# Where four groups' shared feed-forward and routed rows stand in the order of a cross-attention and mixture-of-experts kernel

## What was changed

Group 1's feed-forward moves from around group 4's rows to behind group 4's prefix sums; group 0's, which stood ahead of everything, is now the one around group 4's rows, with both halves of its up products ahead of the turns and its down products between them. Group 4's `low` stands ahead of group 0's additions on VectorE. Group 6's feed-forward moves from behind the tiles to ahead of them, so that only group 7's stays in `LATE`. The statistics and the scaling of group 4's normalization move up in VectorE's list.

```diff
-            return {4: (1,), 5: (2,), 6: (3,), 7: (4, 5)}[g]
-        LATE = (6, 7)
+            return {4: (0, 1), 5: (2,), 6: (3,), 7: (4, 5, 6)}[g]
+        LATE = (7,)
 ...
 # TensorE
                 prefix(3)
-                ups(pe, 0, 0)
-                ups(pe, 0, 1)
-                downs(pe, 0, 0)
-                downs(pe, 0, 1)
                 for g in range(HALF, NG):
                     this, *more = ffns(g)
                     ups(pe, this, 0)
+                    if g == HALF:
+                        ups(pe, this, 1)
+                        turnx(g, 0)
+                        downs(pe, this, 0)
+                        turnx(g, 1)
+                        downs(pe, this, 1)
+                        router(g)
+                        prefix(g)
+                    else:
                         turnx(g, 0)
 ...
 # ScalarE
+                guess(4)
                 weigh(3)
-                guess(4)
                 normed(4)
                 guess(5)
-                nc.scalar.preload_act_table_set("gelu_and_others")
-                for h in range(2):
-                    for f in range(KS):
-                        gelu(act, 0, h, f)
-                high(4)
 ...
                     gelu(act, this, 0, 1)
+                    if g == HALF:
+                        gelu(act, this, 1, 0)
+                        gelu(act, this, 1, 1)
+                        high(g)
+                        outx(g, 0)
+                        outx(g, 1)
 ...
                     weigh(g)
                     if g + 1 < NG:
                         normed(g + 1)
+                        if more:
+                            nc.scalar.preload_act_table_set("gelu_and_others")
+                        for n in more:
+                            for h in range(2):
+                                for f in range(KS):
+                                    gelu(act, n, h, f)
                         high(g + 1)
 ...
 # VectorE
+                stats(4, 1)
+                variance(4, 0, J)
                 logits(3)
                 best(3)
                 which(3)
-                stats(4, 1)
+                scaling(4, 0, J, TH, 1.0)
                 assign(3)
                 weigh(3)
-                variance(4, 0, J)
                 stats(5, 1)
-                scaling(4, 0, J, TH, 1.0)
                 stats(6, 1)
                 stats(7, 1)
                 variance(5, J, TH)
-                scaling(5, J, TH, TH, 1.0)
-                for h in range(2):
-                    for f in range(KS):
-                        geglu(dve, 0, h, f)
-                for h in range(2):
-                    addffn(dve, 0, h)
                 for g in range(HALF, NG):
                     this, *more = ffns(g)
-                    low(g)
                     if g > HALF:
+                        low(g)
                         weights(experts(g - 1)[2:])
                     for h in range(2):
                         for f in range(KS):
                             geglu(dve, this, h, f)
+                    if g == HALF:
+                        low(g)
+                        addffn(dve, this, 0)
+                        scaling(5, J, TH, TH, 1.0)
+                        addffn(dve, this, 1)
                     logits(g)
 ...
                     weights(experts(g)[:2])
+                    if g + 1 < NG:
+                        for n in more:
+                            for h in range(2):
+                                for f in range(KS):
+                                    geglu(dve, n, h, f)
+                            for h in range(2):
+                                addffn(dve, n, h)
```

More of the change, by code:

```diff
@@ L659, in _ @@
                     ups(pe, this, 0)
[L660 to L669, removed]
+                    if g == HALF:
[7 more added lines that the diff above has]
+                    else:
+                        turnx(g, 0)
+                        upg(pe, this, 1, 0)
+                        upa(pe, this, 1, 0)
+                        turnx(g, 1)
+                        upg(pe, this, 1, 1)
+                        upa(pe, this, 1, 1)
+                        router(g)
+                        downs(pe, this, 0)
+                        prefix(g)
+                        downs(pe, this, 1)
                     if g == NG - 1:
@@ L907, in _ @@
                 outx(3, 1)
+                guess(4)
                 weigh(3)
-                guess(4)
                 normed(4)
                 guess(5)
-                nc.scalar.preload_act_table_set("gelu_and_others")
-                for h in range(2):
-                    for f in range(KS):
-                        gelu(act, 0, h, f)
-                high(4)
                 for g in range(HALF, NG):
                     this, *more = ffns(g)
-                    if g > HALF:
-                        nc.scalar.preload_act_table_set("gelu_and_others")
+                    nc.scalar.preload_act_table_set("gelu_and_others")
                     gelu(act, this, 0, 0)
                     gelu(act, this, 0, 1)
[L923 to L926, removed]
+                    if g == HALF:
[4 more added lines that the diff above has]
+                        outx(g, 1)
+                    else:
+                        outx(g, 0)
+                        gelu(act, this, 1, 0)
+                        outx(g, 1)
+                        gelu(act, this, 1, 1)
                     weights(experts(g)[:2])
@@ L1372, in _ @@
                     which(g)
-                    addffn(dve, this, 0)
+                    if g > HALF:
+                        addffn(dve, this, 0)
                     assign(g)
                     weigh(g)
-                    addffn(dve, this, 1)
+                    if g > HALF:
+                        addffn(dve, this, 1)
                     weights(experts(g)[:2])
+                    if g + 1 < NG:
[5 more added lines that the diff above has]
+                                addffn(dve, n, h)
                 table()
```

## The program it belongs to

```python
x = x + birwkv(layernorm(x), ctx, ctx, w, u)     # x: 128 x 64 x 128
h = layernorm(x)                                  # 8192 tokens x 128
ys = geglu(h @ Ws1 + bs1) @ Ws2 + bs2             # shared, hidden size 256
val, idx = top_k((h @ Wr + br) / 1.5, 2)          # 12 experts, 2 for each token
yr = sum over the two of softmax(val) * (geglu(h @ We1[e] + be1[e]) @ We2[e] + be2[e])   # hidden 384
out = x + ys + yr
```

## Where the time went without the edit

| | |
|---|---|
| median of 3 runs | 553.21 us (551.95 to 555.98) |
| the profiled execution's own time | 555.71 us |
| its span in the profile | 554.0 us |
| granted TensorE clock, mean | 0.878 |
| busy: TensorE / VectorE | 423.5 / 418.9 us |
| busy: GpSimd / ScalarE | 324.6 / 312.3 us |
| 128 scatters of rows (L1529) | 131.7 us, 1029 ns each |
| 140 scatters of expert outputs (L1538) | 158.0 us, 1129 ns each |
| 8 loads of expert outputs at the end | 1024 KB each, 11.9 us to landing (median) |

### Profiler output for the unedited kernel

The page is one execution under the profiler, slowest core; times in us unless marked ns, Lnnn a source line. Parts: engine busy times, 40 slices in busy tenths (PEclk is TensorE's granted clock), DMA queues, the critical chain, the costliest instruction groups (busy, mean ns, idle before and its releaser), DMA issues.

```text
span 554.0 us, 15409 instructions
## 1 busy us (share of the span) xinstructions
PE 423.5 (76%) x4714; PEld 345.5 (62%) x4714; DVE 418.9 (76%) x1120; ACT 312.3 (56%) x571; POOL 324.6 (59%) x314
## 2 busy tenths in 40 slices
PE   6698316956449737585399999999999999998950
PEld 2198316845226525253288888889888888987640
DVE  6789797867966847576177878778787887877497
ACT  3963778534266938560066666666666666765300
POOL 5502203777775677777227668586765866657270
PEclk9978857768679987797799999999999999999965
DMA  8960010621512644519336454544533334211599
GB/s 217 277 152 1 2 38 17 186 91 55 178 53 73 201 137 132 174 50 154 60 64 102 84 86 90 98 87 79 91 73 80 83 74 84 50 36 39 213 406 293
DMA packets 111549, 61.77 MB, mean 112 GB/s; under 512 B 63475, under 2 KB 104657, under 8 KB 110448
## 3 DMA queue, kind: packets, MB, share of 16 engines
q1 hardware_dynamic: 102896, 43.85, 33.3%
q0 software_dynamic: 8576, 16.93, 10.6%
HBM read 24.53 MB, written 23.63 MB: 87 GB/s over the span
## 4 chain that ended last, share of the span: by engine, by line
PE 44%; POOL 8%; issue 5%; DVE 4%; DMA 2%; ACT 2%; SPq 0%; ACTq 0%; DVEq 0%
POOL sorted_rows L1529 8%; PE p_cy L715 5%; PE p_cy L714 5%; PE p_cy L716 4%; PE p_nd L697 3%; PE p_ga L699 3%; PE p_ga L697 3%; PE p_nd L699 3%; PE p_nd L698 3%; PE p_ga L698 3%; PE p_cy L697 2%; DMA sorted_rows<-rows,slot 2%; DVE acc L387 2%; PE p_cy L717 2%; PE p_cy L698 1%
## 5 line engine op out<-in xcount | busy, mean ns | idle before, releaser
L1538 POOL DMA_INDIRECT expert_out<-dens,ct x140 | 158.0, 1129 | 89.1 <-DVE dens L1398 53.4
L1529 POOL DMA_INDIRECT sorted_rows<-rows,slot x128 | 131.7, 1029 | 71.2 <-issue 46.0
L957 ACT ACTIVATE xn<-p_nd,vcol 128x256 f32<-128x256 f32 (+1 forms) x150 | 69.0, 460 | 60.8 <-PE p_nd L699 58.8
L1419 DVE SCALAR_TENSOR_TENSOR ex<-p_ga,vup,xn 128x256 f32<-128x256 f32 (+1 forms) x150 | 68.8, 466 | 39.1 <-ACT xn L957 23.7
L715 PE MATMUL p_cy<-region,rows 128*128 x420 | 82.1, 221 | 0.0
L716 PE MATMUL p_cy<-region,rows 128*128 x420 | 81.5, 219 | 0.0
L714 PE MATMUL p_cy<-region,rows 128*128 x420 | 80.2, 220 | 1.6 <-DVE dens L1398 1.4
L1408 DVE SCALAR_TENSOR_TENSOR rows<-ex,rows 128x768 f16<-128x768 f32 (+1 forms) x75 | 67.9, 905 | 7.0 <-ACT rows L947 2.5
L947 ACT ACTIVATE rows<-ex 128x768 f16<-128x768 f32 (+1 forms) x75 | 59.4, 792 | 0.8 <-DVE ex L1419 0.8
L573 PE MATMUL p_xT<-identh,rows 128*128 128x128 f16 x128 | 14.7, 285 | 51.9 <-DVE rows L1105 46.4
L957 ACT ACTIVATE xn<-p_cy,vcol 128x256 f32<-128x256 f32 (+1 forms) x75 | 34.5, 460 | 33.5 <-PE p_cy L699 32.0
(11 more groups left out here) (339 smaller groups left out, 1267.6 us busy)
## 6 DMA issues: line engine op xcount, KB each, us to landing
region<-expert_out SPq DMA_DIRECT2D x8, 1024.0 KB, 11.9
acc<-in_x_dram SPq DMA_DIRECT2D x8, 512.0 KB, 6.8
ct<-in_ctx_dram SPq DMA_DIRECT2D x8, 512.0 KB, 7.3
rows<-rows SPq DMA_DIRECT2D x8, 512.0 KB, 4.2
out_dram<-acc SPq DMA_DIRECT2D x8, 512.0 KB, 5.1
wst<-in_L_ffn_We_dram SPq DMA_DIRECT2D x6, 384.0 KB, 4.3
region<-in_L_ffn_We_dram SPq DMA_DIRECT2D x6, 384.0 KB, 4.2
expert_out<-dens,ct POOLq DMA_INDIRECT x140, 2.7
```

What stands on the lines that cost most here:

```text
L957: nc.scalar.activation(tgl[:, k, 0:size(c)], p_tg[k][:, 0:size(c)], ACT.Gelu, scale=DOWN, bias=vcol[:, bass.ds(e * (2 * KR) + KR + k, 1)]) ...
L1419: nc.vector.scalar_tensor_tensor(thid[:, c % R, k, 0:size(c)], p_ta[k][:, 0:size(c)], vup[:, bass.ds(e * (2 * KR) + k, 1)], tgl[:, k, 0:si ...
L1529: pool.indirect_dma_start(out=sorted_d, out_offset=bass.IndirectOffsetOnAxis(ap=slot[:, k, j, m:m + 1], axis=0), in_=rows[:, k, j, m, :], ...
L1538: pool.indirect_dma_start(out=y_d, out_offset=bass.IndirectOffsetOnAxis(ap=tmeta[:, c, h, 1:2].bitcast(U32), axis=0), in_=tyo[:, c % R, h, ...
```

## Measured

New time over old: 0.9969, so close to no change.

The changed kernel takes 553.47 us (median of 20 runs, 551.68 to 557.96). The kernel before, timed beside it, takes 555.74 us (median of 20 runs, among them the three that stand ahead of the prediction, whose own median was 553.21). The ratio is 0.9969, 95% interval 0.9956 to 0.9983: 0.31% faster, about 1.7 us, where 3 us (0.54%) had been forecast. The time lies 0.5 us above the range.

The account below looks back on a forecast made before the run. GpSimd, whose row scatters the expert tiles wait for, was taken to bound the kernel around the change. From 553.2 us, 2 us off ahead of the tiles and 1 us at the end gave 550.2 us, range 546.5 to 553.

Parts of the forecast that it names:

- Group 4's rows would reach their first scatter 2.8 us earlier: Ahead of group 4's scatters: rows' second half starts some 4 us earlier, about 2.8 us left after group 0's down products.
- Group 5's rows would be late and GpSimd would wait 0.8 us: Between groups 4 and 5: group 1's feed-forward delays group 5's last weight to about 201.3; GpSimd waits, leaving 2 us.
- Group 6's feed-forward would fit the idle time ahead of the tiles: On TensorE before the first tile: about 9.8 us of group 6's work fits 9.62 us of idle.
- At the end 1 us would come from group 6's work being gone: After the tiles: TensorE and 4.4 us of VectorE freed, but DMA engines busy throughout; 1 us counted.
- The sum was taken from 553.2 us: Whole kernel: 553.2 us before, minus 2 and minus 1, gives 550.2 us.
- The strongest way to the other side: Group 5's rows several us after GpSimd is free, first tile pushed back by group 6's products: together 556 us.

## Review

### Why the prediction was wrong

The direction was right, the size was not, and the time lies outside the range. The measured outcome is 0.31% (0.17 to 0.44%) faster, about 1.7 us, where 3 us were forecast. The main cause is TensorE's clock: thinning out TensorE's work around group 4's rows left it at 1.2 GHz for part of the products ahead of the router, which took 6.91 us instead of 5.35 at full speed, so that group 4's rows reached their first scatter 1.1 us earlier and not 2.8. With TensorE kept busy there by 44 matmuls that nobody reads, the same kernel took 550.58 us, ratio 0.9929 (0.9905 to 0.9954), about 4 us less than the kernel before.

**Group 4's rows would reach their first scatter 2.8 us earlier: the step that failed.** The step allowed 1.2 us for group 0's down products ahead of the router and nothing for a lower clock. Its first part held: VectorE's instruction that makes the remainder of the rows starts 3.7 us earlier (4 us forecast), counted from the last addition of the recurrence that mixes the tokens, which stands ahead of all that is changed (26.1 us behind it before, 22.4 after). But the first scatter follows that addition after 37.7 us instead of 38.8, a gain of 1.1: 2.6 us are lost behind the remainder, not 1.2. In the kernel before, TensorE had the products of two groups back to back here and was granted 0.84 of full speed from 157 to 176 us and 1.00 from 176 to 182 us. After the change it waited 6.2 us for the gelus, worked 4 us, waited 2.34 us for the remainder, and was granted 0.73 and 0.72. Eight transposes took 1.04 us instead of 0.61 and a group of four of the instructions of group 0's down products 1.17 instead of 0.66, in TensorE's list ahead of the router. With the gaps filled the granted clock was 1.00, the products from the first transpose to the router took 1.6 us less, and the scatter followed after 34.6 us. Another 1.3 us of this came from group 0's up products, which the kernel before, too, had begun at half clock; that part is a gain beyond the forecast and no loss of the change. The Trainium skill, in "TensorE: Matmul & The Clock Gate", section "HAM oscillation — how this bites in real kernels", describes the same pattern: a wait between groups of matmuls drops the clock, and the next group starts cold. The waits there, for loads, are longer (about 3 to 5 us). In this case's traces the transposes behind the 2.34 us took 1.04 us, and 0.61 where the gaps had been filled.

**Group 5's rows would be late and GpSimd would wait 0.8 us: too small, but about the right sum at the first tile.** Group 5's last weight came 5.8 us later counted from the same addition (4.6 forecast), and GpSimd waited 2.11 us between scatters that otherwise follow each other after 0.30 us. Group 6's first scatter stood 45.0 us behind group 4's, against 43.6 before: 1.8 us more of waiting, 0.4 us less of scatters. By the first tile 0.95 us were lost, against 0.8 forecast. But with the feed-forward of groups 1 to 3 each placed one group later (and group 6's back behind the tiles), so that the wait vanished, group 6's first scatter still stood 44.9 us behind group 4's, since the scatters now took longer, single ones up to 2.09 us instead of 0.96. The traces show what they met: in all eight profiles every scatter of these groups that took over 1.2 us, 45 in all, started while VectorE was making the low half of an expert's weights or the remainder of a group's rows, and ended 0.82 to 0.88 us behind that instruction. So an earlier scatter gains only as far as it does not run into one of these; no run moved them, so what that would give stays open.

**Group 6's feed-forward would fit the idle time ahead of the tiles: held.** TensorE's gap of 9.62 us became 0.60 us. The first tile was not visibly pushed back by it: with and without it, it starts about 6 us behind the start of the last scatter (5.99 before, 6.17 after).

**At the end 1 us would come from group 6's work being gone: nearly the right sum, for the most part from another place.** VectorE's last addition ended 4.3 us earlier (550.06 to 545.75), but the span ended 7.15 us behind it instead of 3.94, and the DMA engines were busy up to that addition (share 1.01 from 526 to 540 us and 1.11 from 540 to 550 us): from the first load of the expert outputs to the end it took 35.98 us instead of 36.38. In these profiles the end gave no more than this 0.4 us. Moving group 6 alone still measured 0.9975 (0.9958 to 0.9991), about 1.4 us. A gain of that size comes from the clock alone: 44 unread matmuls in the gap ahead of the tiles, with group 6 left at the end, measured 0.9977 (0.9961 to 0.9993). With the gap filled in either way the first tile's matmuls start 0.11 us apart instead of 0.21, and the granted clock from 274 to 290 us is 1.00 instead of 0.84.

**The sum was taken from 553.2 us.** That was the median of three runs; twenty runs, those three among them, gave 555.74 for the same kernel. So of the 3.3 us between the forecast 550.2 and the measured 553.47 us, 2.5 are the level of the kernel before, and the rest is the gain that was too small. The forecast difference of -3 us would have stood at 552.7 from there.

**The strongest way to the other side, group 5 several us late and the tiles pushed back, did not happen**: group 5's first scatter came 0.3 us later on the page, the first tile 0.9 us.

What is settled and what is not: that the clock around group 4's rows held back about as much as the whole change gained (about 2 us by the ratios, against 1.7) is shown by the run that kept TensorE busy. That the new order of the rows and group 6's place gain about alike is measured (0.9979 and 0.9975 when moved alone), within intervals of about 0.16% each way; each alone is small enough that these intervals nearly reach 1. A first suspect, the statistics of group 4 moved up on VectorE, was put back alone and left the first scatter where it was (37.86 us behind the last addition of the mixing, against 37.68).

### What to carry to other kernels

When a change takes matmuls out of a stretch in which TensorE already waits, read the granted clock of that stretch before pricing what is left there: the remaining products may run at half speed, and if they stand on the path that matters this can take back much of the gain (here 1.6 us). Work that must be done anyway can fill a gap ahead of a long run of matmuls, where it also keeps the clock up for them, and unread matmuls in a gap show how much the clock holds back there. For effects of a few microseconds, compare stretches from a common instruction, since the first 143 us of the page, the same in both kernels, differed by a microsecond here, and leave the level of a three-run median its own share of the range.

### What the runs showed of the hardware

- 44 unread matmuls in three gaps made the changed kernel about 2 us faster again (0.9969 to 0.9929). After waits of 6.16 and 2.34 us with 4.2 us of work between them TensorE ran at 1.2 GHz (eight transposes 1.04 us); with the gaps filled and 0.61 us of waiting left ahead of the transposes it ran at 2.4 GHz from 157 to 182 us (granted clock 1.00, eight transposes 0.62 us).
- A scatter of 128 rows that GpSimd issued took 0.96 us, and up to 2.1 us when it started while VectorE made the low half of an expert's weights (1.35 us) or the remainder of a group's rows (1.22 us). All 45 scatters of groups 4 to 7 over 1.2 us, in eight profiles, ended 0.82 to 0.88 us behind such an instruction's end.
- VectorE's addition of 128x1024 elements took 1.21 to 1.23 us when GpSimd was idle and, in the profiles before and after the change, 2.8 to 3.25 us while GpSimd added from the same memory. The Trainium skill, in "SBUF — State Buffer", section "🔬 SBUF: two separate sides", tells of a port pair that the two share and lock for a whole instruction. The traces agree: moved ahead of GpSimd's first addition, group 0's two additions took 1.23 and 1.22 us (timeline of VectorE after), where they had taken 2.90 and 3.25 (timeline of VectorE before, shown first).

```profile
525.74 2.90 DVE L387 TENSOR_TENSOR acc<-acc,region 128x1024 f32<-128x1024 f32 x1
528.67 3.25 DVE L389 TENSOR_TENSOR acc<-acc,region 128x1024 f32<-128x1024 f32 x1
```

```profile
521.88 1.23 DVE L387 TENSOR_TENSOR acc<-acc,region 128x1024 f32<-128x1024 f32 x1 [5.41 <-DMA region<-expert_out]
523.14 1.22 DVE L389 TENSOR_TENSOR acc<-acc,region 128x1024 f32<-128x1024 f32 x1
```
